# Output bias of two attentions: one bfloat16 product of three exact parts with ones, in place of fp32 products with one row

### What does this kernel compute?

```python
# layer 0: layernorm(x) attends to the context
out = out.transpose(0, 2, 1, 3).reshape(b, s, d)
return jnp.einsum('bsd,ed->bse', out, wo_w) + wo_b
...
# layer 1: the value bias b_v goes through W_o as well
vh = _split_heads(v @ W_v + b_v, B)
...
out = out.transpose(0, 2, 1, 3).reshape(B, -1, H * D_K)
return out @ W_o + b_o
...
x = x + jnp.tanh(g_xattn[0]) * _L0_xattn_ref(_layernorm(x, axis=-1), ctx_1024, ctx_1024, ...)
x = x + jnp.tanh(g_ffn[0]) * _L0_ffn_ref(_layernorm(x, axis=-1), ...)
x = x + jnp.tanh(g_xattn[1]) * _L1_xattn_ref(_layernorm(x, axis=-1), ctx_1024, ctx_1024, ...)
x = x + jnp.tanh(g_ffn[1]) * _L1_ffn_ref(_layernorm(x, axis=-1), ...)
```

### What was edited?

The bias row is broadcast over 128 partitions as fp32 (in layer 1 the product of the value bias with `wo` is made on all 128 partitions, too, and added). VectorE splits it into three bfloat16 parts, each the rest that the ones before left, and places part i in partition i of `row_sum` by multiplying with column i of the identity. TensorE then multiplies 128x128 bfloat16 ones with `row_sum`, repeated for both tiles, ahead of the two products with `wo`. The split is done once for each layer; in layer 0 VectorE waits for the small weights before it.

```diff
         top8y = sb("top8y", [P, HTILES, TOPK0])
-        ones1 = sb("ones1", [1, P])
-        crow = sb("crow", [1, P])
+        row_f = sb("row_f", [P, P])
+        row_part = sb("row_part", [P, 3, P], BF16)
+        row_sum = sb("row_sum", [P, P], BF16)
...
-                "weights", "prep",
+                "weights", "row", "prep_row", "prep",
...
             load_experts()
-            sp.wait_ge(s_setup, 8)
+            sp.wait_ge(s_setup, 7)
             for h in range(HALVES):
...
                 S = layers[L]
-                pe.wait_ge(s_setup, 8)
+                pe.wait_ge(s_setup, 7)
                 pe.wait_ge(S["weights"], N_SMALL[L])
                 if L:
-                    pe.matmul(w2[0:1, 384:512], bcol[:, 2:3], wo[:], start=True, stop=True).then_inc(S["bias_row"], 1)
+                    pe.matmul(w2[:, 384:512], bcol[:, 2:3].to_broadcast([P, P]), wo[:], start=True, stop=True).then_inc(S["bias_row"], 1)
                     pe.wait_ge(S["prep"], 1)
-                row = crow[0:1, :] if L else brow[0:1, 0, :]
                 mask, totals, bases = ((masks, total, base), (masks1, total1, base1))[L]
...
                         pe.wait_ge(S["at_copied"], B + 1)
+                        if B == 0:
+                            pe.wait_ge(S["row"], 7)
+                        pe.matmul(w1[:, 0:GTOK], ones[:], row_sum[:].unsqueeze(1).to_broadcast([P, 2, P]), start=True, stop=False, skip_group_check=True)
                         for t in range(2):
-                            pe.matmul(w1[:, t * P:(t + 1) * P], aT[:, t * P:(t + 1) * P], wo[:], start=True, stop=False, skip_group_check=True)
-                            mm = pe.matmul(w1[:, t * P:(t + 1) * P], ones1[:], row, start=False, stop=True, skip_group_check=True)
+                            mm = pe.matmul(w1[:, t * P:(t + 1) * P], aT[:, t * P:(t + 1) * P], wo[:], start=False, stop=True, skip_group_check=True)
                         mm.then_inc(S["y"], 1)
...
             dve.memset(zero[:], 0.0).then_inc(s_setup, 1)
-            dve.memset(ones1[:], 1.0).then_inc(s_setup, 1)
...
                 E = (E0, E1)[L]
+
+                def split_row():
+                    for i in range(3):
+                        dve.wait_ge(S["row"], 2 * i + 1)
+                        a = dve.tensor_copy(row_part[:, i, :], row_f[:])
+                        if i < 2:
+                            a.then_inc(S["row"], 1)
+                            dve.wait_ge(S["row"], 2 * i + 2)
+                            a = dve.tensor_tensor(row_f[:], row_f[:], row_part[:, i, :], ALU.subtract)
+                        a.then_inc(S["row"], 1)
+                    dve.wait_ge(S["row"], 6)
+                    dve.tensor_scalar(row_sum[:], row_part[:, 0, :], cst[:, C_ID:C_ID + 1], None, ALU.mult).then_inc(S["prep_row"], 1)
+                    for i in (1, 2):
+                        dve.wait_ge(S["prep_row"], i)
+                        a = dve.scalar_tensor_tensor(row_sum[:], row_part[:, i, :], cst[:, C_ID + i:C_ID + i + 1], row_sum[:], ALU.mult, ALU.add)
+                        a.then_inc((S["prep_row"], S["row"])[i - 1], 1)
+
                 if L == 0:
...
                     dve.tensor_scalar(gscale[:], gates[:, 2:3], RSCALE, None, ALU.mult)
+                    dve.wait_ge(S["weights"], N_SMALL[L])
+                    dve.tensor_copy(row_f[:], brow[:, 0, :]).then_inc(S["row"], 1)
+                    split_row()
                 else:
...
                     dve.wait_ge(S["bias_row"], 1)
-                    dve.tensor_tensor(crow[:], w2[0:1, 384:512], brow[0:1, 0, :], ALU.add)
+                    dve.tensor_tensor(row_f[:], w2[:, 384:512], brow[:, 0, :], ALU.add).then_inc(S["row"], 1)
+                    split_row()
                 dve.tensor_scalar(bk4[:], cst[:, C_HM:C_HM + 4], bcol[:, 1:2] if L else 0.0, None, ALU.mult).then_inc(S["prep"], 1)
...
                 def norm_stats(unit, first_tile, tiles):
```

### What did one profiled run look like?

One profiled execution on the slowest core, in us unless ns is written; L12 is line 12 of the kernel. 1 busy time (PEld: TensorE's weight loads), 2 busy tenths in 40 slices (PEclk: granted clock), 3 DMA queues, 4 the chain that ended last, 5 costly groups with the idle time before them and its releaser, 6 DMA issues.

```text
span 1255.0 us, 28092 instructions
## 1 busy us (share of the span) xinstructions
PE 1017.3 (81%) x8918; PEld 863.0 (69%) x8918; DVE 736.3 (59%) x2622; ACT 601.0 (48%) x1497; POOL 676.2 (54%) x749
## 2 busy tenths in 40 slices
PE   3888889885899999999995368786878987999930
PEld 2666666663689999998984246565666766999930
DVE  3568888865678778665563344666656544324422
ACT  1666666631245555555553224554545634666610
POOL 1106666667777750277555566677666634005435
PEclk9999999955999999999997565887767767999975
DMA  6434666412547766677764222331212112223322
GB/s 179 109 82 115 175 177 176 149 63 88 153 141 218 213 208 172 177 217 213 198 196 138 59 83 66 89 96 52 54 46 77 35 48 64 81 73 106 107 68 67
DMA packets 251184, 151.49 MB, mean 121 GB/s; under 512 B 56178, under 2 KB 236578, under 8 KB 251042
## 3 DMA queue, kind: packets, MB, share of 16 engines
q1 hardware_dynamic: 164706, 68.91, 20.1%
q0 software_dynamic: 20480, 41.98, 11.5%
q10 hardware_dynamic: 65856, 38.81, 10.5%
HBM read 77.24 MB, written 72.35 MB: 119 GB/s over the span
## 4 chain that ended last, share of the span: by engine, by line
PE 56%; DVE 17%; POOL 10%; issue 7%; ACT 5%; DMA 3%; SPq 1%; POOLq 0%; DVEq 0%; ACTq 0%
PE bank L745 7%; PE bank L773 6%; PE bank L811 6%; PE bank L821 6%; DVE x L1517 5%; PE bank L557 4%; PE bank L570 4%; PE bank L760 3%; PE bank L727 2%; PE bank L625 2%; PE bank L624 2%; POOL late_rows L1612 2%; POOL late_rows L1633 2%; PE bank L586 2%; DMA expert_results<-arena 2%
## 5 line engine op out<-in xcount | busy, mean ns | idle before, releaser
L1597 POOL DMA_INDIRECT expert_rows<-xn2T,slot x256 | 252.3, 985 | 89.8 <-issue 84.1
L1612 POOL DMA_INDIRECT xn2T<-expert_results,slot x128 | 121.8, 952 | 125.8 <-DMA expert_results<-arena 56.2
L1612 POOL DMA_INDIRECT late_rows<-expert_results,slot x128 | 123.7, 966 | 48.0 <-issue 36.3
L557 PE MATMUL bank<-cst,work 128*128 128x128 f32 x512 | 102.0, 333 | 48.6 <-ACT sg L941 40.3
L888 ACT ACTIVATE work<-bank 128x512 f32<-128x512 f32 x128 | 76.6, 598 | 132.8 <-PE bank L557 129.1
L745 PE MATMUL bank<-wexp,arena 128*128 x768 | 135.0, 319 | 0.0
L1633 POOL DMA_INDIRECT late_rows<-expert_results,slot1y x64 | 62.1, 970 | 128.6 <-DMA expert_results<-yb 98.8
L773 PE MATMUL bank<-wexp,arena 88*128 x768 | 107.1, 283 | 14.4 <-DVE arena L1435 12.6
L745 PEld LDWEIGHTS bank<-wexp,arena 128*128 128x128 f32 x768 | 114.6, 190 | 4.3 <-issue 0.4
L1020 ACT ACTIVATE arena<-bank,wcopy 128x128 f32<-128x128 f32 x320 | 91.3, 369 | 52.0 <-PE bank L811 52.0
L983 ACT ACTIVATE arena<-bank 128x176 f32<-128x176 f32 x224 | 69.5, 317 | 90.0 <-PE bank L745 49.7
(11 more groups left out here) (205 smaller groups left out, 2196.0 us busy)
## 6 DMA issues: line engine op xcount, KB each, us to landing
arena<-expert_rows SPq DMA_DIRECT2D x384, 64.0 KB
expert_results<-arena ACTq DMA_DIRECT2D x96, 256.0 KB
expert_rows<-zero SPq DMA_DIRECT2D x288, 64.0 KB
arena<-in_ctxT ACTq DMA_DIRECT2D x32, 256.0 KB
expert_rows<-xn2T,slot POOLq DMA_INDIRECT x320
xg<-expert_rows SPq DMA_DIRECT2D x80, 64.0 KB
expert_results<-yb ACTq DMA_DIRECT2D x20, 256.0 KB
wx<-in_mix SPq DMA_DIRECT2D x16, 256.0 KB
```

Source lines behind the costliest of these rows:

```text
L557: mm = pe.transpose(w[:, bb * P:(bb + 1) * P], work[:, u, bb * P:(bb + 1) * P], ident)
L1597: pool.indirect_dma_start(xs, bass.IndirectOffsetOnAxis(ap=slot[:, t, k:k + 1], axis=0), xn2all[:, t, :].bitcast(I32), None).then_inc(s_sc ...
L1612: pool.indirect_dma_start(yg[h][:, t // 2 % 2, t % 2, k, :].bitcast(I32), None, ys, bass.IndirectOffsetOnAxis(ap=slot[:, t, k:k + 1], axis ...
```

### How fast was the old version?

| what | value |
|---|---|
| time, median of 3 runs | 1282.88 us (1261.41 to 1288.42) |
| time of the profiled execution | 1256.85 us |
| its span | 1255.0 us |
| granted TensorE clock, mean | 0.858 |
| PE busy | 1017.3 us, 81% of the span |
| DVE busy | 736.3 us, 59% |
| ACT busy | 601.0 us, 48% |
| POOL busy | 676.2 us, 54% |
| PE busy from 60 to 400 us | 296.69 of 340 us, at a clock of 0.92 |
| PE busy from 760 to 980 us | 173.42 of 220 us, at a clock of 0.72 |

### Faster or slower?

Run time went down by 3.0%.

The kernel became faster: the median of ten runs is 1237.37 us (1226.87 to 1239.65), beside 1279.82 us before (1261.41 to 1288.42, ten runs), and the ratio is 0.9704 with an interval of 0.9649 to 0.9759. Ratios here leave disturbed runs out while medians hold all runs, so the two can differ a little. The profiled execution took 1227.88 us with a span of 1226.0 us; before it was 1256.85 and 1255.0 us.

The account below looks back on a forecast made before the run. The prediction took TensorE's order of work to pace layer 0's attention, and layer 1's TensorE to wait behind ScalarE. It summed -10 - 5 + 2.5 to about -12.5 us and stated 1268 us, range 1244 to 1284 us.

Parts of the forecast that it names:

- A group saves about 0.71 us: Layer 0's attention, TensorE: two tiles' bias products, 0.84 us, give way to one bfloat16 product of 0.13 us.
- 11.4 us, of which I count 10: Layer 0's attention: 0.71 us saved per group over 16 groups, as the values VectorE waits for start earlier.
- a shorter TensorE only waits longer. I count half: Layer 1's attention: TensorE idles behind ScalarE's reading of the logits, so about 5 of 11.4 us are saved.
- The 38.4 us of waits behind ScalarE: Layer 1: TensorE's idle time behind ScalarE's reading of the logits, whose chain runs through layer norm and GpSimd.
- What it said of GpSimd: Layer 1: the chain behind TensorE's 38.4 us of waits runs through GpSimd, busy with gathers; about 5 us saved.
- 2.5 us for the split of the bias row on VectorE: Nine added VectorE operations per layer: 2.5 us paid in full before layer 0's first statistics, nothing counted in layer 1.
- The way to a slower kernel: Layer 1's clock, 0.72 of full speed, falls further with less work: about 1300 us; slower by over 2% has chance 0.05.
- The sum: Whole kernel: -10 for layer 0, -5 for layer 1, +2.5 for the split, about -12.5 us or 1%.

### Why was the prediction wrong?

The change replaced, in each of 32 groups, two fp32 bias products with one row by one bfloat16 product with 128 rows. The main cause of the measured outcome is that a stretch of TensorE's work on the path, from the first bias or output product of a group to the next other product ("the projection"), fell from 1.66 to 0.66 us at the full clock and from 2.79 to 1.20 us at the low one, 68.1 to 30.2 us over all groups. With full-row work put in until it took 1.64 us again, the kernel took 1255.6 us, against 1233.2 us without that work and 1266.0 us before on the same chip: 22.4 of 32.8 us came back. The other 10.4 us are not time in the projection; they go with a higher granted clock, and their cause is argued, not shown. The prediction forecast -12.5 us and gave 1244 us as its lower bound; the ratio of 0.9704 is about -38 us.

- **The removed price was mis-sized: "A group saves about 0.71 us".** The prediction priced the two bias products at 0.42 us each and kept the output products at their old price. The new product cost 0.12 us, as it had said (0.13). But the one-row bias products had made the output products between them dear as well: 0.42 us each before, 0.27 us after, without an edit to them. The saving was 1.00 us. With the old fp32 products kept in number and order and only their operands filled up to 128 rows, the middle products cost 0.22 us and the projection 1.09 us, so 0.57 of the 1.00 us is the row count alone. The sign was in the timeline before the change: an output product, two records, took 0.42 us, where four records of a turn of the same 128 by 128 took 0.41 us (211.41 to 211.82).
- **Layer 0, "11.4 us, of which I count 10",** gave 15.4 us from its first to its last residual, 1.00 us in each step. The mechanism was right: TensorE's order sets the pace, and VectorE's idle time ahead of its reciprocal fell with it (2.60 to 1.60 us). But little of it reached the end: the change in layer 0 alone had a ratio of 0.9969, with 1 inside its interval, and in its one trace the stretch of the experts behind it was 5.7 us longer than before and the second attention 3.2 us. Which wait takes this is open.
- **Layer 1, "a shorter TensorE only waits longer. I count half", was the step that failed most.** The 38.4 us of waits behind ScalarE were read as slack that takes the gain. They changed little (33.9 us in the answering stretch), and the gain came all the same: the change in layer 1 alone had a ratio of 0.9839 (0.9788 to 0.9891), about 20 us, where 5 were counted. The projection stands on the same loop as those waits, between the copy of the turned attention output and the residual that the layer norm, the logits and the next step wait for; before, 32 of the 35.7 us of projections from the first to the last residual lay on the chain that ended last. In one execution of the changed kernel that stretch lost 20.3 us with 18.9 us of projections. The prediction also priced layer 1 at full-clock costs; at the low clock a group saved up to 1.59 us. What it said of GpSimd was not all wrong: in a second execution the stretch lost 11.4 us with 17.6 us of projections, and GpSimd's gathers of late rows held 40.7 us of the chain, where they had held 17.4 us. How much of layer 1's gain is time in the projection and how much the clock is not settled.
- **The start, 2.5 us for the split of the bias row on VectorE,** was right: 2.7 us. In layer 1 none of its operations lies on the chain that ended last.
- **The way to a slower kernel, a clock that falls as work leaves TensorE,** went the other way. The runs of the kernel before had a median clock of 0.848 and 0.849 on two chips, those of the changed one 0.869 and 0.870, the last beside the 0.849. With as much time in the projection as before but full-row products in it, the clock was 0.893 and the time 10.4 us under the kernel before. So up to a third of the 32.8 us on that chip may have come with the clock. Two edits of the row count alone moved the clock the same way: the old fp32 products filled to 128 rows had 0.888 beside 0.848, and the bfloat16 product cut to three rows 0.86 beside 0.869 and 0.870, with a longer projection. That products of few rows hold the clock down is the reading that fits these runs, but no run changes the clock and nothing else, so it is argued, not shown.
- **The sum** of -12.5 us, taken from the 1282.88 us known then, gives 1270 us and not the 1268 us that was stated; nothing hangs on it.

### What carries over to other kernels?

A product with one row is priced by what it does to its neighbours, too: look at the distance between starts of the full-row products beside it, and compare it with an equal product in a run of its own. Fill the operand with zero rows, or use a constant with 128 rows, before rewriting the arithmetic; here the old fp32 form with filled rows had a ratio of 0.9775, beside 0.9704 of the whole change. Before a wait is counted as slack, ask whether the work that shrinks lies on the loop that feeds that wait, and look for it in the chain that ended last: here 32 of 35.7 us of it were there, and the change in that layer alone was worth about 20 us, where 5 were counted. Price it at the clock that the stage really has (1.59 us saved in a group at the low clock, 1.00 at the full one). And read a stretch in more than one execution: layer 1 of the changed kernel took 255.2 us in one and 264.1 us in another.

### What did the runs show of the hardware that was not expected?

Alternating products of one row and of 128 rows cost TensorE time in this kernel: alternating fp32 products took 0.42 us each with one-row neighbours and 0.22 us with 128-row ones, and one three-row bfloat16 product in a group cost 0.19 us more than the same with 128 rows. The weight load of a product started 0.11 us ahead of the product where both neighbours had 128 rows (204.64 and 204.75), and together with it where one of them had one row (209.58 and 209.58) or three (203.43 and 203.44). The Trainium skill, TensorEngine Tiling (Array Packing), in Key Properties, says that changing the tiling mode drains TensorE; the 0.42 against 0.22 us agree with it, though no run here shows the array's mode.

Filled rows also went with a higher granted clock: in the second attention 0.84 in the kernel that was padded with full-row products, against 0.72 in the kernel before, with about as much time in the projection. These are single executions, and the changed layer 1 had 0.73, 0.75 and 0.81 in three executions; but the clocks over whole runs do not overlap (0.888 to 0.894 padded, 0.822 to 0.863 before on that chip). The Trainium skill, TensorE: Matmul & The Clock Gate, in the part on the clock gate, says that the clock is set by how busy the array has recently been. The records here agree so far that the clock goes between its two levels (1.2 and 2.4 GHz) in the second attention, where TensorE has gaps (busy 223.2 of 275.5 us, mean clock 0.72), and stays at the upper one for most of the first (201.8 of 226.0 us, 0.94). The recorded busy time does not show why the padded kernel is granted more than the one before: it is higher in the kernel with the lower clock (223.2 of 275.5 us against 196.5 of 269.0 us), and products last longer at the low level (two records of a bias product 0.79 us there, 0.48 us at the full clock).
